# An interaction layer in 64 steps: one split moved ahead, one split share enlarged, gather indices read where they lie

### Which function is being tuned?

```python
# e: (1024, 32, 64), rows gathered from 32 embedding tables by ids
def _cin_layer(h, x0, W, b):
    z = einsum('bhd,bmd->bhmd', h, x0).reshape(bsz, H * M, d)
    return relu(einsum('bcd,oc->bod', z, W) + b[None, :, None])
out0 = _cin_layer(e, e, W0, b0)                 # 128 outputs
direct1 = _cin_layer(out0[:, :64, :], e, W1, b1)  # 128 outputs
z = sum(concatenate([out0[:, 64:, :], direct1], axis=1), axis=-1)
h = concatenate([z, dense_ctx], axis=1)
h = maximum(h @ W_top1 + b_top1, 0.0)
h = maximum(h @ W_top2 + b_top2, 0.0)
y = h @ W_top3
```

### Which lines change?

TensorE's step does the split part of (1,3) of the step before ahead of the half-turn pairs and the whole part of (0,0); for the units of layer 1 the order stays. (1,1) has 2560 split columns where it had 2304; GpSimd's share of (1,0) is 1792 of 2560 columns where it was 1536. The gather reads its indices in `rows`, and the copy into `idx_now` with its semaphore and a wait is gone.

```diff
-SPLIT_COLS = {(0, 0): 4 * BANK, (1, 0): 5 * BANK, (1, 1): 9 * BANK // 2, (1, 2): 9 * BANK // 2, (1, 3): 5 * BANK}
-FAR_COLS = {(1, 0): 3 * BANK, (1, 3): 7 * BANK // 2}
+SPLIT_COLS = {(0, 0): 4 * BANK, (1, 0): 5 * BANK, (1, 1): 5 * BANK, (1, 2): 9 * BANK // 2, (1, 3): 5 * BANK}
+FAR_COLS = {(1, 0): 7 * BANK // 2, (1, 3): 7 * BANK // 2}
...
-            def pick(k, g):
-                nc.gpsimd.tensor_copy(idx_now[g][:, :], rows[:, bass.ds(k * 4, 4)]).then_inc(idx_ready, 1)
...
                 if first == 0:
                     wait(pool, store_done[g], (nth - 1) * 32)
-                    pool.wait_ge(idx_ready, k + 1)
-                if last == 4 and c + 1 < NB:
-                    wait(pool, gather_done[1 - g], (nth_of(c + 1, j, 2) - 1) * 64)
-                    pick(k + 1, 1 - g)
                 for s in range(first, last):
                     nc.gpsimd.indirect_dma_start(
                         out=gathered[g][:, s * D:(s + 1) * D], out_offset=None, in_=table,
-                        in_offset=bass.IndirectOffsetOnAxis(ap=idx_now[g][:, s:s + 1], axis=0),
+                        in_offset=bass.IndirectOffsetOnAxis(ap=rows[:, 4 * k + s:4 * k + s + 1], axis=0),
                     ).then_inc(gather_done[g], 16)
...
+                    if before and x[0] == 0:
+                        split_before()
                     if x[0] == 0 and c + 1 < DIRECT:
                         pairs(c + 1, acc, start=True)
                     elif x[0] == 0:
                         turn_pairs(k + 1)
...
                     whole_part(x, index, slot, sslot, acc)
-                    if before:
-                        kb, far = (k - 1, is_far(c - 1, before[0])) if pos == 0 else (k, is_far(c, before[0]))
-                        split_part(before[0], index - 1, before[2], before[3], before[1],
-                                   fars(kb, before[0]) if far else None)
+                    if before and x[0] == 1:
+                        split_before()
```

More of the change, by code:

```diff
@@ L125, in build_tower @@
         rows = sb("rows", [P, NB * 4], i32)
-        idx_now = [sb(f"idx_now{g}", [P, 4], i32) for g in range(2)]
         gathered = [sb(f"gathered{g}", [P, 4 * D]) for g in range(2)]
@@ L194, in build_tower @@
         rows_ready = sem("rows_ready")
-        idx_ready = sem("idx_ready")
         gather_done = [sem(f"gather_done{g}") for g in range(2)]
@@ L439, in _ @@
             pool.wait_ge(rows_ready, 1)
-            pick(0, 0)
             gather(0, None)
@@ L727, in step, with split_before @@
                     acc = out1[b] if x[0] == 1 else layer0_acc(c)
+                    def split_before():
+                        kb, far = (k - 1, is_far(c - 1, before[0])) if pos == 0 else (k, is_far(c, before[0]))
+                        split_part(before[0], index - 1, before[2], before[3], before[1],
+                                   fars(kb, before[0]) if far else None)
+                    if before and x[0] == 0:
+                        split_before()
                     if x[0] == 0 and c + 1 < DIRECT:
```

### Where does the old version spend its time?

The page is one execution under the profiler, slowest core; times in us unless marked ns, Lnnn a source line. Parts: engine busy times, 40 slices in busy tenths (PEclk is TensorE's granted clock), DMA queues, the critical chain, the costliest instruction groups (busy, mean ns, idle before and its releaser), DMA issues.

```text
span 2093.4 us, 23482 instructions
## 1 busy us (share of the span) xinstructions
PE 2055.0 (98%) x7116; PEld 1311.5 (63%) x7116; DVE 2027.9 (97%) x784; ACT 1590.7 (76%) x4938; POOL 1329.1 (63%) x450
## 2 busy tenths in 40 slices
PE   3999999999999999999999999999999999999999
PEld 1666666666666666666666666666666666666664
DVE  4999999999999999999999999999999999999992
ACT  2778778778778778778778778778778778778774
POOL 4667667667667667667667667667667667666210
PEclk9999999999999999999999999999999999999999
DMA  6787677777677677677777677777776677677640
GB/s 192 181 198 163 173 188 161 173 188 161 172 190 160 172 188 161 173 189 161 173 188 160 173 189 159 174 190 156 175 190 157 174 191 156 174 191 157 165 89 1
DMA packets 163520, 351.98 MB, mean 168 GB/s; under 512 B 24609, under 2 KB 84769, under 8 KB 163266
## 3 DMA queue, kind: packets, MB, share of 16 engines
q1 hardware_dynamic: 155202, 342.09, 68.1%
q0 software_dynamic: 8192, 8.40, 1.6%
HBM read 187.34 MB, written 12.59 MB: 96 GB/s over the span
## 4 chain that ended last, share of the span: by engine, by line
PE 92%; DVE 3%; issue 2%; DMA 1%; ACT 1%; POOL 1%; SPq 0%; DVEq 0%; POOLq 0%; ACTq 0%
PE out L594 89%; DVE prods L491 2%; PE out L667 1%; DVE low L518 1%; DMA gathered<-table,idx_now 1%; PE out L714 1%; POOL gathered L427 1%; DMA hid<-act 0%; ACT out L801 0%; PE out L703 0%; PE out L717 0%; PE out L696 0%; PE spare L703 0%; PE spare L696 0%; ACT prod_hi L763 0%
## 5 line engine op out<-in xcount | busy, mean ns | idle before, releaser
L594 PE MATMUL out<-prods,w_sb 128*128 128x512 f32 (+1 forms) x2304 | 998.9, 574 | 33.3 <-DVE prods L499 21.2
L436 POOL TENSOR_TENSOR low<-prods,prod_hi 128x1536 fp32r<-128x1536 f32 x125 | 474.3, 3794 | 605.6 <-ACT prod_hi L763 605.6
L491 DVE TENSOR_TENSOR prods<-rot,hid 128x4096 f32<-128x4096 f32 x193 | 851.2, 4410 | 5.2 <-DMA hid<-act 5.2
L427 POOL DMA_INDIRECT gathered<-table,idx_now x256 | 785.7, 3069 | 60.0 <-issue 53.0
L594 PEld LDWEIGHTS out<-prods,w_sb 128*128 128x128 f32 x2304 | 433.2, 190 | 433.0 <-issue 361.3
L518 DVE TENSOR_TENSOR low<-prods,prod_hi 128x2304 fp32r<-128x2304 f32 (+3 forms) x320 | 630.8, 1972 | 2.1 <-ACT prod_hi L765 2.0
L765 ACT CAST prod_hi<-prods 128x2304 fp32r<-128x2304 f32 (+3 forms) x320 | 515.9, 1612 | 139.3 <-PE out L594 103.9
L594 PE MATMUL out<-prod_hi,w_hi 128*128 128x512 f32 (+1 forms) x1536 | 616.7, 469 | 3.0 <-DVE low L518 2.8
L491 DVE TENSOR_TENSOR prods<-rot,spare 128x4096 f32<-128x4096 f32 x126 | 555.2, 4406 | 5.4 <-ACT spare L777 5.4
L594 PE MATMUL out<-low,w_hi 128*128 128x512 f32 (+1 forms) x1536 | 489.3, 386 | 0.0
L763 ACT CAST prod_hi<-prods 128x1536 fp32r<-128x1536 f32 x125 | 197.2, 1578 | 302.9 <-PE out L594 300.2
(11 more groups left out here) (54 smaller groups left out, 513.6 us busy)
## 6 DMA issues: line engine op xcount, KB each, us to landing
rot<-xs SPq DMA_DIRECT2D x256, 512.0 KB, 7.3
hid<-act SPq DMA_DIRECT2D x128, 512.0 KB, 7.8
hid<-act SPq DMA_DIRECT2D x256, 256.0 KB, 7.7
base<-xs SPq DMA_DIRECT2D x64, 512.0 KB, 6.3
xs<-gathered SPq DMA_DIRECT2D x64, 128.0 KB, 7.0
stack<-turn_hi SPq DMA_DIRECT2D x124, 64.0 KB
stack<-turn_lo SPq DMA_DIRECT2D x124, 64.0 KB
gathered<-table,idx_now POOLq DMA_INDIRECT x256, 7.5
```

The costliest lines, as they stand in the source:

```text
L427: nc.gpsimd.indirect_dma_start(out=gathered[g][:, s * D:(s + 1) * D], out_offset=None, in_=table, in_offset=bass.IndirectOffsetOnAxis(ap=i ...
L436: nc.gpsimd.tensor_tensor(low_prod[sslot][:, c], split_prod[sslot][:, c], prod_hi[slot][:, c].bitcast(fp32), ALU.subtract).then_inc(far_lo ...
L491: nc.vector.tensor_tensor(prod[sslot], tiles[:, :, :], factor.to_broadcast([P, NT, N]), ALU.mult).then_inc(prod_ready, 1)
L594: return nc.tensor.matmul(acc[:, at_col:at_col + z.shape[-1]], w, z, start=start, stop=stop)
```

### How long did it take before?

| | |
|---|---|
| median of three runs | 2095.41 us (2094.63 to 2095.56) |
| the profiled execution | 2095.21 us, span 2093.4 us |
| TensorE busy | 2055.0 us (98%) |
| VectorE busy | 2027.9 us (97%) |
| ScalarE busy | 1590.7 us (76%) |
| GpSimd busy | 1329.1 us (63%) |
| `out` matmuls of L594 on the chain that ended last | 89% |
| granted TensorE clock, all 40 slices | 9 tenths or more |
| copies of indices on GpSimd (L415), 64 | 71.7 us |

### Did it help?

The kernel now needs 11.5% more time.

| | before | changed |
|---|---|---|
| median of four runs | 2095.43 us (2094.63 to 2095.56) | 2335.84 us (2332.71 to 2340.79) |
| ratio | | 1.115, 95% interval 1.113 to 1.117 |
| profiled execution, span | 2093.4 us | 2333.4 us |
| VectorE busy | 2027.9 us (97%) | 2260.3 us (97%) |
| TensorE busy | 2055.0 us (98%) | 2102.5 us (90%) |

A forecast was written before the change was run, and what follows sets the result against it. VectorE was taken to bound the loop, with TensorE close behind. TensorE's chain made the loop 13.05 + 19.15 = 32.2 us instead of 31.42; 0.75 us over 62 steps, 47 us, gave 2141 us, range 2108 to 2154 us.

The forecast's parts named there:

- VectorE's instructions keep their durations of before: VectorE from the product of (1,2) to the next low part of (1,3): 18.88 us as before, 0.27 more for (1,1).
- The moved split makes TensorE wait in order for the low part of (1,3): TensorE's wait and work in a row free the buffer for (1,2) late: loop 32.2 us, 47 us over 62 steps.
- The index copy on GpSimd may lengthen the 1.42 us low part of (1,0): VectorE's low part of (1,0): 1.42 us with GpSimd's index copy, about 1.21 without, a possible gain of 0.2 us a step.
- By columns VectorE neither gains nor loses.: VectorE's low parts: 256 columns leave that of (1,0) and 256 join that of (1,1), so no gain or loss.

### Why was the prediction wrong?

The prediction said slower, 2141 us, at most 2154; the kernel took 2335.84 us. The direction was right and the size was five times too small, because the main cause was not among its terms. (Its own figures, 32.2 us a step instead of 31.42, give 0.78 us a step and 48 us, where it wrote 0.75 and 47; nothing hangs on that.)

**The main cause.** VectorE's half-turn subtraction is a small instruction (`turn_lo`, 128 columns, 0.28 us) between the low part of (0,0) and the product of (1,1), and both its inputs are in SBUF. The moved split lets GpSimd's subtraction for (1,0) start about 0.3 us before it, and the half-turn subtraction then lasts until GpSimd is done; call this a hold. It took 3.76 us on average, 216 us more over 62 steps, of 240 us lost; 17 us are the larger split share of (1,1). When GpSimd alone was made to wait until that subtraction was done, the kernel took 2157.35 us; when the half-turn subtraction was instead put behind the product of (1,1), which reads one factor from PSUM, it took 2157.65 us. With TensorE's old order and all else changed it took 2143.75 us.

**How the moved split did it.** ScalarE has two buffers for high parts, so the high part of (1,0) waits until TensorE has done the split of (1,3). Before, this cost ScalarE 3.89 us of idle time in a step, and that wait was what put the start of GpSimd's 3.5 us inside the 4.4 us of the product of (1,1), whose one factor is in PSUM and which is not held. With the split of (1,3) done first, ScalarE starts 0.03 us after the product of (1,0) where it was 1.94 us, and GpSimd meets low part, half-turn subtraction and product in that order. The prediction looked at what TensorE's new order meant for TensorE and for the product buffers, and not at when ScalarE and GpSimd would start. The step that failed was that VectorE's instructions keep their durations of before, whenever GpSimd works beside them: it said that VectorE would need 18.88 us plus 0.27 us from the product of (1,2) on and its usual time elsewhere.

**The moved split makes TensorE wait in order for the low part of (1,3), and its chain then frees a product buffer late: 32.2 us a step instead of 31.42.** This happens, but only shows where the hold is gone. With GpSimd made to wait, TensorE waited for that low part in each of the 50 steps between 300 and 1900 us, up to 1.3 us, and VectorE idled up to 1.0 us (46.8 us in 49 waits) ahead of the product of (1,2). With the half-turn subtraction put later, one product of (0,0) began at 1017.11 and the next at 1049.54, 32.43 us apart and 0.2 us more than forecast; about half of it is the low part of (1,3), which took 1.07 us where 0.94 had been used. That kernel lost 62 us for the forecast 47. So this mechanism was right and slightly undersized. In the changed kernel as it is the held VectorE comes to that product later than the buffer does, and its idle time there is 4 us in all over 300 to 1900 us, not 1 us a step. It is a real cost that the changed kernel as measured hardly shows.

**The index copy on GpSimd may lengthen the 1.42 us low part of (1,0), worth 0.2 us a step.** Wrong. With the copy taken away alone the low part took 1.43 us and the kernel 2094.58 us, ratio 0.9994 (0.9985 to 1.0004). The extra 0.2 us was the same hold, by the last 0.3 us of GpSimd's subtraction: with the moved split alone GpSimd's subtraction was done within 0.1 us of the low part's turn, and the low part took 1.22 us with the index copy running beside it, as the prediction's scaling of 1.21 had it. The 1.42 us were the trace's sign of the mechanism ahead of the change, and the prediction put them down to the smaller of two GpSimd instructions that touched that low part.

**"By columns VectorE neither gains nor loses."** True of the columns, not of the time. With the old order the larger shares and the indices in place cost 48 us together. The indices alone cost nothing, which leaves the shares; they were not run by themselves. 0.27 us a step is the longer low part of (1,1). The 256 columns taken off the low part of (1,0) brought nothing, since GpSimd's subtraction grew from 3.5 to 4.05 us and held it until 1.1 us past its turn (1.91 us in steps where 0.95 would do).

**The rule behind the hold.** The page "SBUF — State Buffer" of the Trainium skill, section "Who interferes with whom", says that VectorE and GpSimd share a pair of SBUF ports which is locked for a whole instruction, that a VectorE instruction with two SBUF inputs contends with a GpSimd instruction that reads SBUF while one with a single SBUF input, outside the 2-port modes, does not, and that "Issue order, not op shape, decides who blocks." By that rule the traces agree on all three: `turn_lo`, with two SBUF inputs, took 4.06 us beside GpSimd's subtraction; a product with one SBUF and one PSUM input took 4.41 us in the same place, as always; and with TensorE's old order GpSimd's own subtraction stretched from 4.05 to 4.61 us when a low part was there first.

### What carries over to other kernels?

Where VectorE and GpSimd both work from SBUF, draw for each GpSimd instruction which VectorE instruction lies beside it and how many SBUF tensors that one reads, and let GpSimd start beneath one that reads only one and lasts longer. A wait elsewhere that looks like loss may be what keeps that alignment; before removing it, work out when GpSimd will start instead, and if needed hold it by a semaphore. In a profile, look at the duration of small instructions and at those a few tenths too long, since this kind of waiting was counted as busy time here and appeared in no list of waits.

### What did the runs show of the hardware that was not expected?

A held VectorE instruction of 128 columns lasted up to 4.07 us in the changed kernel. In all 57 held steps it ended 0.14 to 0.16 us after GpSimd's 1792-column subtraction, and it showed no idle time. A VectorE product that reads PSUM for one factor ran beside that subtraction at no cost to either: 4.41 us for the product and 4.01 to 4.08 us for the subtraction.

GpSimd's gather instructions depend on their neighbour too. In the changed kernel the 192 of them, from 100 us on, that began beneath a product with a PSUM factor took 0.94 to 0.96 us. In the kernel before, the 116 that began beneath a product with two SBUF inputs took 4.02 to 5.00 us. That they wait for the same port as GpSimd's subtraction is argued from this, not tested by itself. It also makes GpSimd's start, and so the hold, change from step to step: with the moved split alone 28 gathers took 8.66 to 8.68 us, each of them ahead of a half-turn subtraction that was not held, and the half-turn subtraction took 3.51 us in one step and 0.28 us in the next.
